# Logits of an attention stage: one fp32 product per head in 32-row tiles, in place of three fp32r products per bank

**Trace summary.** The page is one execution under the profiler, slowest core; times in us unless marked ns, Lnnn a source line. Parts: engine busy times, 40 slices in busy tenths (PEclk is TensorE's granted clock), DMA queues, the critical chain, the costliest instruction groups (busy, mean ns, idle before and its releaser), DMA issues.

```text
span 380.9 us, 8454 instructions; the slowest of 8 cores (377.9 to 380.9 us)
## 1 busy us (share of the span) xinstructions
PE 333.5 (88%) x2968; PEld 308.4 (81%) x2968; DVE 325.5 (85%) x755; ACT 273.6 (72%) x690; POOL 261.0 (69%) x233
## 2 busy tenths in 40 slices
PE   0489899999999999999994999999898979997782
PEld 0379799999999999999994997777777767875671
DVE  0488889999989999999997899699989998989764
ACT  2487977779878788887763554896868686967940
POOL 6433887688887798687796594956595757657521
PEclk9999899999999999999999798999999999999987
DMA  6933042110121111101000000000000000000000
GB/s 122 265 90 98 15 99 71 29 57 23 34 71 31 55 57 35 49 3 55 2 3 0 0 2 3 1 3 2 3 0 15 2 16 1 15 12 5 16 15 28
DMA packets 8474, 13.35 MB, mean 35 GB/s; under 512 B 2032, under 2 KB 4208, under 8 KB 8432
## 3 DMA queue, kind: packets, MB, share of 16 engines
q1 hardware_dynamic: 8048, 11.76, 11.1%
q0 software_dynamic: 384, 1.05, 1.0%
HBM read 11.75 MB, written 1.05 MB: 34 GB/s over the span
## 4 chain that ended last, share of the span: by engine, by line
PE 47%; DVE 34%; issue 6%; ACT 5%; POOL 5%; DMA 3%; DVEq 0%; POOLq 0%
PE bank L1218 25%; PE bank L1279 11%; DVE lmax L933 4%; DVE lsum L949 4%; PE bank L1234 4%; DVE nmx L960 3%; DVE u_all L941 2%; DVE gate_all L941 2%; ACT x_res L670 2%; POOL emb L354 2%; PE bank L1250 2%; PE bank L1252 2%; DMA emb<-in_tok_emb,idx 2%; DVE qv L997 2%; DVE nt L920 2%
## 5 line engine op out<-in xcount | busy, mean ns | idle before, releaser
L861 DVE SCALAR_TENSOR_TENSOR u_all<-bank,par,u_all 128x254 f32<-128x254 f32 (+2 forms) x192 | 77.0, 464 | 1.7 <-ACT u_all L558 1.5
L1218 PE MATMUL bank<-xh,win_h 128*128 128x256 f32 x256 | 54.4, 295 | 1.4 <-ACT xh L511 1.4
L1218 PE MATMUL bank<-xl,win_h 128*128 128x256 f32 x256 | 52.7, 288 | 0.0
L1218 PE MATMUL bank<-xh,win_l 128*128 128x256 f32 x256 | 52.7, 288 | 0.0
L670 ACT ACTIVATE x_res<-bank,nmx 128x128 f32<-128x128 f32 x128 | 45.8, 397 | 5.5 <-DVE nmx L960 5.4
L367 POOL TENSOR_TENSOR ul_all<-u_all,uh_all 128x512 fp32r<-128x512 f32 x32 | 41.4, 1295 | 8.2 <-ACT u_all L577 8.2
L373 POOL TENSOR_TENSOR yl<-u_all,yh 128x512 fp32r<-128x512 f32 x32 | 41.1, 1297 | 4.4 <-ACT yh L519 4.3
L1218 PEld LDWEIGHTS bank<-xh,win_h 128*128 128x128 f32 x256 | 41.2, 198 | 1.9 <-issue 1.8
L1218 PEld LDWEIGHTS bank<-xh,win_l 128*128 128x128 f32 x256 | 41.1, 197 | 0.0
L1218 PEld LDWEIGHTS bank<-xl,win_h 128*128 128x128 f32 x256 | 41.0, 197 | 0.0
L431 POOL TENSOR_TENSOR x_res<-x_res,srec 128x512 f32<-128x512 f32 x31 | 32.4, 1059 | 12.3 <-DVE srec L965 12.3
(11 more groups left out here) (161 smaller groups left out, 1047.1 us busy)
## 6 DMA issues: line engine op xcount, KB each, us to landing
win_raw<-in_win SPq DMA_DIRECT2D x8, 512.0 KB, 5.7
wo_raw<-in_wo SPq DMA_DIRECT2D x4, 512.0 KB, 3.8
wc_raw<-in_wc SPq DMA_DIRECT2D x8, 128.0 KB, 2.8
out<-zn SPq DMA_DIRECT2D x8, 128.0 KB, 1.7
wb_raw<-in_wb SPq DMA_DIRECT2D x4, 128.0 KB, 4.9
protos<-in_protos SPq DMA_DIRECT2D x32, 0.2 KB
win_raw<-in_wq SPq DMA_DIRECT2D x1, 512.0 KB, 4.1
win_raw<-in_wkv SPq DMA_DIRECT2D x1, 512.0 KB, 4.3
```

The source lines that it names most:

```text
L861: nc.vector.scalar_tensor_tensor(dst[:, :, n:T], src[:, :, 0:T - n], par[:, k_par, 4 * m + 3 - n:4 * m + 4 - n], dst[:, :, n:T], ALU.mult, ...
L1218: last = nc.tensor.matmul(outp, l(k), r(k), start=(n == 0), stop=(n == 3 * chunks - 1))
```

**Timings so far.**

| | us |
|---|---|
| device time, three runs | 382.6, 382.67, 386.21 |
| device time, median | 382.67 |
| span of the profiled execution, slowest core | 380.9 |
| spans of the eight cores | 377.9 to 380.9 |
| busy PE / DVE / ACT / POOL | 333.5 / 325.5 / 273.6 / 261.0 |
| chain that ended last: PE / DVE | 47% / 34% of the span |

**Reference program.**

```python
def heads(W):
    return (x @ W.T).reshape(Bx, Tx, H, dim).transpose(0, 2, 1, 3)
Q, K, V = (heads(Wq), heads(Wk), heads(Wv))          # H = 16 heads, dim = 16
scale = jnp.clip(jnp.exp(logit_temp), 0.01, 20.0)
projK = jnp.einsum('bhtd,dp->bhtp', K, planes_T).reshape(Bx, H, Tx, l_tables, k_bits)   # 8 tables, 4 bits
logitsK = jnp.einsum('bhtlk,kr->bhtlr', jnp.tanh(projK) / scale, protos_T)              # r = 16 corners
probsK = jax.nn.softmax(logitsK, axis=-1).reshape(Bx, H, Tx, s)                         # s = 128
bucket_K = jnp.einsum('bhts,bhtd->bhsd', probsK, K)
bucket_V = jnp.einsum('bhts,bhtd->bhsd', probsK, V)
scores = jnp.einsum('bhtd,bhsd->bhts', Q, bucket_K) / jnp.sqrt(jnp.float32(dim))
attn = jax.nn.softmax(scores, axis=-1)
out = jnp.einsum('bhts,bhsd->bhtd', attn, bucket_V)
```

**Change tried.** The high and low parts of the tanh and of the table are left out, with the second tanh of ScalarE and the two differences of GpSimd for each pair of sequences. The logits are sixteen fp32 products a sequence: 32 rows (one head) x 128 columns. Bank j now holds head j of every chunk (before: bank c held chunk c), so that two row tiles write to two banks in turn; the first half fills banks 0 and 1, the second banks 2 and 3. The softmax goes bank by bank as before, and the buckets read the new order and wait for all four banks of it. The first wait of each half is for `es_in` of its last bank, where each bank had its own.

```diff
--- before.py
+++ after.py
@@ -115,7 +115,6 @@
         wk_rows = sb("wk_rows", [P, KC, D])
         planes = sb("planes", [P, P // HD * W])
         protos = sb("protos", [P, HQ * S])
-        protos_h, protos_l = (uh_all[:, i].rearrange("p m t -> p (m t)")[:, 0:HQ * S] for i in range(2))
         wp_h, wp_l = sb("wp_h", [P, KC, HEADS * W], F32R), sb("wp_l", [P, KC, HEADS * W], F32R)
         scal = sb("scal", [P, 8])
         wq_h, wkv_h = (win_h[0][:, :, k * HEADS * W:(k + 1) * HEADS * W] for k in range(2))
@@ -129,8 +128,7 @@
         nt = sb("nt", [P, TS, D])
         nh = [win_l[1][:, i, KC * TS * T:2 * KC * TS * T].rearrange("p (k s t) -> p k s t", k=KC, s=TS) for i in range(2)]
         nl = [win_l[1][:, i, 0:KC * TS * T].rearrange("p (k s t) -> p k s t", k=KC, s=TS) for i in range(2)]
-        th_f = u_all[:, 2].rearrange("p m t -> p (m t)").rearrange("p (s c t) -> p s c t", s=TS, c=HC)
-        th_h, th_l = (win_h[1][:, i, :].rearrange("p (s c t) -> p s c t", s=TS, c=HC) for i in range(2))
+        th = u_all[:, 2].rearrange("p m t -> p (m t)").rearrange("p (s c t) -> p s c t", s=TS, c=HC)
         qp = emb[:].rearrange("p n d -> p (n d)").rearrange("p (a s c t) -> p a s c t", a=2, s=TS, c=HC)
         kv = win_raw[:].rearrange("p k (a w) -> p (k a) w", a=2)
         e = [gate_all[:].rearrange("p a m t -> p (a m t)").rearrange("p (c s) -> p c s", c=HC),
@@ -183,11 +181,9 @@
         zeroed, blocks = sem("zeroed"), sem("blocks")
         wp_done, wp_high, wp_low = sem("wp_done"), sem("wp_high"), sem("wp_low")
         temp_exp, scales, protos_full = sem("temp_exp"), sem("scales"), sem("protos_full")
-        protos_high, protos_low = sem("protos_high"), sem("protos_low")
         xt_gained, xt_ready, xt_bo = sem("xt_gained"), sem("xt_ready"), sem("xt_bo")
         stat_in, mv_in, var_in, rstd_in, n_in = (sem(f"{n}_in") for n in ("stat", "mv", "var", "rstd", "n"))
         n_turned, n_high, n_low = sem("n_turned"), sem("n_high"), sem("n_low")
-        th_low = sem("th_low")
         logits_in, lmax_in, shifted, e_in = sem("logits_in"), sem("lmax_in"), sem("shifted"), sem("e_in")
         lsum_in, lrec_in, p_in = sem("lsum_in"), sem("lrec_in"), sem("p_in")
         s_in, smax_in, es_in, srec_in = sem("s_in"), sem("smax_in"), sem("es_in"), sem("srec_in")
@@ -431,14 +427,6 @@
                         nc.gpsimd.tensor_tensor(e2[:, j], e2[:, j], srec[:, j, :].unsqueeze(2).broadcast_to([P, HC, S]),
                                                 ALU.mult).then_inc(share_in, 1)
 
-                    def rest_of_tanh(half):
-
-                        await_taken(pool, (f"p{half}", i + 1))
-                        c = slice(2 * half, 2 * half + 2)
-                        nc.gpsimd.tensor_tensor(th_l[:, :, c], th_f[:, :, c], th_h[:, :, c].bitcast(F32),
-                                                ALU.subtract).then_inc(th_low, 1)
-
-                    new_tables = i % 2 and live(i + 1)
                     if live(i):
 
                         for c in range(HC):
@@ -452,8 +440,6 @@
 
                         pool.wait_ge(res_in, i - 3)
                         nc.gpsimd.tensor_tensor(hb, h, bias[:], ALU.add).then_inc(hb_in, 1)
-                    if new_tables:
-                        rest_of_tanh(0), rest_of_tanh(1)
                     if live(i - 1):
                         share_scores(0), share_scores(1), share_scores(2)
                     if live(i - 1) and i < SEQS:
@@ -633,8 +619,7 @@
                             c = slice(2 * int(kind[1]), 2 * int(kind[1]) + 2)
                             if b:
                                 act.wait_ge(logits_in, HC * b)
-                            nc.scalar.activation(th_f[:, :, c], split, ACT.Tanh)
-                            last = nc.scalar.activation(th_h[:, :, c], split, ACT.Tanh)
+                            last = nc.scalar.activation(th[:, :, c], split, ACT.Tanh)
                         elif kind in ("q0", "q1"):
 
                             c = slice(2 * int(kind[1]), 2 * int(kind[1]) + 2)
@@ -773,8 +758,6 @@
                 nc.scalar.activation(scal[:, 3:4], scal[:, 0:1], ACT.Exp).then_inc(temp_exp, 1)
                 states_parts(STEPS - 1)
                 take_norm(0)
-                act.wait_ge(protos_full, 1)
-                nc.scalar.activation(protos_h, protos[:], ACT.Copy).then_inc(protos_high, 1)
                 y_high_part(STEPS - 1, 0)
                 attention_body(-1)
                 y_high_part(STEPS - 1, 1)
@@ -1187,9 +1170,6 @@
                 nc.vector.tensor_scalar(protos[:], protos[:], scal[:, 4:5], None, ALU.mult).then_inc(protos_full, 1)
                 norm_low(0)
                 y_sum(STEPS - 1, 0), y_sum(STEPS - 1, 1), y_sum(STEPS - 1, 2), y_gate(STEPS - 1, 0), y_sum(STEPS - 1, 3)
-                dve.wait_ge(protos_high, 1)
-                nc.vector.tensor_tensor(protos_l, protos[:], protos_h.bitcast(F32), ALU.subtract
-                                        ).then_inc(protos_low, 1)
                 y_gate(STEPS - 1, 1)
                 z_norm(STEPS - 2, 0)
                 z_norm(STEPS - 2, 1)
@@ -1419,13 +1399,13 @@
                         what = ("bucket", b)
                         await_free(pe, what)
                         await_taken(pe, ("kv", b))
+                        pe.wait_ge(p_in, HQ * b + HQ)
                         for c in range(HC):
-                            pe.wait_ge(p_in, HC * b + c + 1)
                             for j in range(HQ):
                                 hd = c * HQ + j
                                 last = nc.tensor.matmul(bank_of(what)[j * W:(j + 1) * W, c * S:(c + 1) * S],
                                                         kv[:, b % KVS, hd * W:(hd + 1) * W],
-                                                        e[b % 2][:, c, j * S:(j + 1) * S], start=True, stop=True)
+                                                        e[b % 2][:, j, c * S:(c + 1) * S], start=True, stop=True)
                         last.then_inc(filled[order[what][0]], 1)
 
                     def fp8_layer():
@@ -1452,23 +1432,27 @@
                     projections = next_fills(i)
                     if live(i):
 
-                        pe.wait_ge(protos_low, 1)
-                        for c in range(HC):
-                            pe.wait_ge(th_low, 2 * (i // TS) + c // 2 + 1)
-                            if i == 0:
-
-                                if c == 0:
-                                    pe.wait_ge(scanned, STEPS)
-                                elif c < HC - 1:
-                                    pe.wait_ge(y_full, PAIRS * STEPS)
-                                else:
-                                    pe.wait_ge(z_normed, TS * (STEPS - 1))
-                            elif i == 1:
-                                pe.wait_ge(shifted, c + 1)
-                            else:
-                                pe.wait_ge(es_in, HQ * (i - 2) + c + 1)
-                            three(big[c][:], lambda k: th_h[:, i % TS, c, :], lambda k: th_l[:, i % TS, c, :],
-                                  lambda k: protos_h, lambda k: protos_l, 1).then_inc(logits_in, 1)
+                        pe.wait_ge(protos_full, 1)
+                        await_taken(pe, ("p0", i // TS * TS))
+                        await_taken(pe, ("p1", i // TS * TS))
+                        if i == 0:
+
+                            pe.wait_ge(scanned, STEPS)
+                            pe.wait_ge(y_full, PAIRS * STEPS)
+                            pe.wait_ge(z_normed, TS * (STEPS - 1))
+                        for half in range(2):
+                            js = (2 * half, 2 * half + 1)
+                            if i == 1:
+                                pe.wait_ge(shifted, js[-1] + 1)
+                            elif i > 1:
+                                pe.wait_ge(es_in, HQ * (i - 2) + js[-1] + 1)
+                            for c in range(HC):
+                                for j in js:
+                                    rows = slice(j * W, (j + 1) * W)
+                                    last = nc.tensor.matmul(big[j][:, c * S:(c + 1) * S], th[rows, i % TS, c, :],
+                                                            protos[rows, j * S:(j + 1) * S], start=True, stop=True)
+                                    if c == HC - 1:
+                                        last.then_inc(logits_in, 1)
                     if i == 0:
                         residual(STEPS - 1)
                         layer_out(STEPS - 1)
```

**After the run.** The kernel now needs 0.91% more time.

The change took 386.75 us (median of 8 runs, 386.36 to 387.34) where the kernel before took 382.76 (median of 8, 382.31 to 386.21): 4.0 us slower, a ratio of 1.0091 with a 95% interval of 1.0060 to 1.0122. The forecast was 382.2 us, range 379.8 to 384.6, and no change; 386.75 lies above it. The changed kernel itself was timed once, beside the kernel before; the experiments were timed later, where the kernel before took 382.46 and 382.77 us.

The account below looks back on a forecast made before the run. VectorE was taken to lead the chain in the attention part, from about 217 us on. The terms +1.1 - 1.0 - 0.6, about -0.5 us, gave 382.2 us, range 379.8 to 384.6.

Parts of the forecast that it names:

- first bank of logits that fills later: Ahead of `lmax`: first bank full only with its half, so `lmax` starts about 0.3 us later at four waits, +1.1 us.
- one tanh of ScalarE fewer: At 239.8 to 241.8 us: ScalarE loses one of two tanh of about 0.5 us per half, -1.0 us.
- less collision of VectorE with GpSimd: At `qv`, 1.40 us: without GpSimd's eight differences, two or three times -0.25 us, so -0.6 us.
- The rival named: TensorE, idle longer, granted 1.2 GHz in more stretches, at three or four boundaries: about 388 us; slower by over 1% 0.09.
- the likeliest case: Whole kernel: within 1%, chance 0.79, at 382.2 us, with no term for TensorE's clock in the sum.

**Why the prediction was wrong.**

The forecast was 382.2 us, no change, as the sum of a first bank of logits that fills later (+1.1), one tanh of ScalarE fewer (-1.0) and less collision of VectorE with GpSimd (-0.6). Measured were 386.75 against 382.76.

**The main cause, left out of the sum: what the new order of the banks does to the bucket products.** A bank now holds one head of each chunk, and the bucket products are still issued chunk by chunk, so they wait once for all four banks of probabilities. In the kernel before, this single wait changed nothing in the middle of the attention part: the stretches there kept their lengths but for a longer low clock on two cores, whose gaps had not changed. At the last sequence TensorE has nothing else to do, sits idle for 3.5 us, and is then granted 1.2 GHz: the stretch from the last sequence's first maximum to the fifth result grew from 17.5 to 19.4 us on the median core. Only 0.2 to 0.4 us of that is the late products, 1.5 the clock. Three runs show it. The old kernel with nothing but this one wait took 385.1 us, +2.6, and five of its eight cores had the low clock there, by which the stretch took 19.4 or 20.2 us in place of 17.9. The changed kernel with the products in two halves had the stretch at 17.7 us on the four cores that kept 2.4 GHz and at 19.3 on the four that did not. With TensorE's remaining idle 1.65 us filled by repeated products it was 17.7 us on all eight cores, and the kernel took 385.08 us, 1.7 less than the change. By these runs the cause is 1.7 to 2.6 of the 4.0 us. In the change the idle gap was longer than in the old kernel with the one wait (3.46 against 2.90 us), and all eight cores fell; what made that part of the difference was not tried apart. The failing step is that the forecast listed logits, tanh and differences and never priced the changed wait, though it stands in the diff.

**The rival named was right in kind.** The forecast gave as its way to slower that an idler TensorE is granted 1.2 GHz more often, at three or four boundaries with kv projections, logits and input turns, at 388 us, with 0.09 on slower by over 1%; at a ratio of 1.0091 the time is at the edge of the "within 1%" that it gave 0.79. The low clock did come more often, but its largest cost was at the output product of the last sequence, behind the merged wait. A second step failed here: the clock was kept out of the likeliest case. Near 240 us the low level lasted twice as long as before, after two idle gaps of TensorE of 1.44 and 1.87 us (0 and 0.31 before, on two cores 0 and 1.0). The first arose because the shorter logits ended before GpSimd had given out the probabilities of sequence 0, for all four banks of which the products now wait. How many of the eight cores had the longer low clock went roughly with these gaps: all with both; with the buckets in halves, 0.35 and 1.98 us, six in one run and all in another; six with 1.60 us left (the logits of sequence 1 issued twice); five with 1.2 us (the logits bank by bank); none with 0.17 us (both gaps filled). With both filled the stretch between the maxima of sequences 1 and 2 took 15.0 us on all cores, 16.0 in the changed kernel: 1.0 us of clock. The gaps are not all of it: the old kernel with one wait had the longer low clock on two cores though its gaps there were the old ones. The kernel with both filled was slower as a whole (387.9), as the low clock came back at 265 and 350 us, so this microsecond is shown at its place and not as a gain to be had.

**First bank later by 0.3 us, four times: right.** `lmax` starts 1.19 us after the first logits product in place of 0.89, at all four waits. (From the end of `qv` to `lmax` the forecast's rows have 2.6 us, 277.82 to 280.44, and not 2.1; the sum does not use it.) Between sequences 3 and 7, +0.5 us remain of three of them, as `qv` became shorter twice. Issuing the products bank by bank does not mend it: the first bank was full at 1.19 us again and the kernel took 386.83.

**One tanh fewer, -1.0 us: half of it, and hidden.** On the seven cores of three variants of the change (buckets in halves, logits of sequence 1 twice, logits bank by bank) where the clock near 240 us was low no longer than before, the stretch took 15.0 us against 15.5: -0.5. In the changed kernel the longer low clock turned this into +0.5. TensorE and not ScalarE came last there: ScalarE waited 1.7 us for the projection ahead of its tanh.

**GpSimd's differences gone, -0.6 us by less collision: -0.5, and lost elsewhere.** `qv` at the end of two odd sequences did fall from 1.40 to 1.15 us. But at the start two `nt` operations of VectorE took 2.12 us in place of 1.40 beside GpSimd's products with `lrec`. Core 5, before and after:

```profile
226.86 1.43 DVE L920 TENSOR_SCALAR nt<-xt,mv,rstd 128x256 f32<-128x256 f32 x2
```

```profile
227.64 2.12 DVE L903 TENSOR_SCALAR nt<-xt,mv,rstd 128x256 f32<-128x256 f32 x2
```

VectorE came 0.8 us later and GpSimd only 0.5, so they met at another phase. This is the +0.6 us between sequences 0 and 1. It is read from the traces: all cores of the change and of its variants have it, and two cores of the kernel before that met that phase by chance (2.05 us for `nt`, 11.6 us for the stretch). It was not tried in a run of its own.

**The first stretch is in part chance.** Up to the first maximum the change took 12.3 us against 11.7. Six of its profiled cores had the longer low clock near 207 us, and four of the kernel before; among cores that had it the times are 12.2 to 12.5 against 11.8 to 12.1. So about 0.4 of the +0.6 us belongs to the change (0.3 of it the first bank), and the rest to how the cores fell.

The parts, +0.6 to the first maximum, +0.6 `nt`, +0.5 (1.0 clock less 0.5 tanh), +0.5, +1.9 and +0.2, are 4.3 us; from the first `nt` to the end the median grew by 4.5 us, and the whole span by 4.2.

**What to carry to other kernels.**

Go through every wait that a diff touches, also the ones it only merges, and ask at the two ends of a pipeline, where no other work hides them, how much work is left behind the last signal and how long the engine idles before it. Where another engine led, TensorE work that was taken away (4.3 us of busy time here) was no saving, and the price in clock belonged into the likeliest case: list the idle gaps that the shorter work opens. Compare kernels landmark by landmark on all cores and sort the cores by their granted clock: 17.7 against 19.3 us on cores of one run told more than the totals did.

**What the runs showed of the hardware.**

The granted clock of one run differs from core to core: with the bucket products in halves four cores had 1.2 GHz near 350 us and four had none, from the same program. All eight had the same idle gaps of 0.65 and 1.65 us there, so gaps of that size can bring it and need not. After gaps of 1.17 and 0.64 us (the kernel before) no core had it, after one gap of 2.9 us (the old kernel with one wait) five of eight, after one of 3.46 us (the change) all eight. A repair at one place moved the low clock to later places (15.0 us at 240, but 20.4 for 18.2 us at 270).

Two row tiles overlap: sixteen fp32 products of 32 rows x 128 columns took 1.72 us with two row tiles in turn and 2.82 us one tile after the other. Two banks filled in turn were full 1.15 us after the first product, and so was one bank filled alone. The Trainium skill ("TensorE: Matmul & The Clock Gate", Part 3 on packing small matmuls) says that products in distinct row groups run at the same time; by that rule, the trace agrees: two tiles took the time of one for their two banks, and the whole was faster by a factor of 1.64, as neighbouring tiles overlap in part even one after the other.

VectorE beside GpSimd: `qv`, a difference of two tiles in SBUF, took 0.42 us with GpSimd idle, 1.15 beside the score shares and 1.40 beside the tanh differences. Each of the longer ones ended 0.28 to 0.29 us after the GpSimd operation that had begun before it; a GpSimd operation that began 0.17 us after `qv` left it at 0.42 us. So the cost was what remained of the operation already running. The Trainium skill ("SBUF — State Buffer", "Who interferes with whom") says that a VectorE instruction with two SBUF inputs contends with a GpSimd instruction that reads SBUF, by a shared pair of ports, and that issue order decides which of them blocks; by that rule, the trace agrees.
